# The next graph's layer norm spread over slots 39 to 45, a buffer of its own for tile 41, and one adjacency load between two groups of stack copies

## The edit

Tile 41 is copied to a part of `spare` (memory shared with `parts`) rather than to home 0 of `pt`, and its copies no longer wait for `av` of group 9. VectorE's copy of edge tile 6 (`SPARED`) stands ahead of the mask in slot 41. Of the next graph's front, the statistics of slot 39 are split over slots 39 and 40, the aggregation moves from slot 40 to 41, the shift from 40 to 42, ScalarE's four norms from slots 41 to 44 to slots 42 to 45, and GpSimd computes `rstd` after the last edge bias rather than before it. Node 5's adjacency is loaded after two of the four heads of the query stacks rather than after all four.

```diff
+ASIDE = HG * (SWAPPED[-1] + 1) + 1
...
     if g in SWAPPED:
         return h
-    return 3 + (g + 1) % 2 if h == 0 else h - 1
+    assert t != ASIDE
+    return 3 + (g + SWAPPED[-1]) % 2 if h == 0 else h - 1
...
+        def tile_home(t, c):
+            if t == ASIDE:
+                return spare[:, 2 + c, 0:HALF].rearrange("p (m n) -> p m n", n=P)
+            return pt[:, place(t), NT // 2 * c:NT // 2 * (c + 1), :]
...
-            def first_stacks(f, q):
+            def first_stacks(f, q, heads=range(HG)):
...
-                for head in range(HG):
+                for head in heads:
                     stack(head, q)
...
                     mask_adj(b + 1, 4, base)
-                    first_stacks(b + 1, 1)
+                    first_stacks(b + 1, 1, range(2))
                     mask_adj(b + 1, 5, base)
+                    first_stacks(b + 1, 1, range(2, HG))
                     mask_adj(b + 1, 6, base)
...
                 for t in range(NT):
-                    if later and t == NT - 1:
-                        front_rstd(b + 1)
                     edge_bias(o, t, base + t, NT * (b + 1))
+                if later:
+                    front_rstd(b + 1)
...
             def copy(b, t, first):
                 act.wait_ge(tr[0], len(PLAIN) * b + plain_before(t) + 1)
-                if t % HG and (t >= HG or not first):
+                if t % HG and t != ASIDE and (t >= HG or not first):
                     act.wait_ge(av, GROUPS * b + t // HG)
...
-                nc.scalar.copy(pt[:, place(t), 0:NT // 2, :], pT[0][:, :].rearrange("p (m n) -> p m n", n=P)
+                nc.scalar.copy(tile_home(t, 0), pT[0][:, :].rearrange("p (m n) -> p m n", n=P)
                                ).then_inc(pt_made[0], 1)
...
-                    if later and s in (41, 42, 43, 44):
-                        front_norm(b + 1, s - 41)
+                    if later and s in (42, 43, 44, 45):
+                        front_norm(b + 1, s - 42)
...
                 dve.wait_ge(tr[1], len(PLAIN) * b + plain_before(t) + 1)
-                if t % HG and (t >= HG or not first):
+                if t % HG and t != ASIDE and (t >= HG or not first):
                     dve.wait_ge(av, GROUPS * b + t // HG)
...
-                nc.vector.tensor_copy(pt[:, place(t), NT // 2:, :],
+                nc.vector.tensor_copy(tile_home(t, 1),
                                       pT[1][:, :].rearrange("p (m n) -> p m n", n=P)).then_inc(pt_made[1], 1)
...
                         if earlier and s == result_slot(t):
                             result(o, t, pG[bank("sum", t)])
+                    if earlier and s == EDGE + 4 + 4 * SPARED:
+                        edge_copy(o, SPARED)
                     if s + 2 < TILES:
                         mask(b, s + 2, not earlier, made)
...
                         t = (s - EDGE - 4) // 4
-                        edge_copy(o, t)
+                        if t != SPARED:
+                            edge_copy(o, t)
...
+                    if later and s == 42:
+                        front_shift(b + 1)
                     if s in TURNED:
...
-                    if later and s in (34, 38, 39):
-                        for n in {34: (3,), 38: (2,), 39: (0, 1)}[s]:
-                            front_stats(b + 1, n)
-                    if later and s == 40:
+                    if later and s in (34, 38, 39, 40):
+                        front_stats(b + 1, {34: 3, 38: 2, 39: 0, 40: 1}[s])
+                    if later and s == 41:
                         front_aggregate(b + 1)
-                        front_shift(b + 1)
...
-                            moving = pt[:, place(HG * g + h), m, :]
+                            moving = tile_home(HG * g + h, m // 4)[:, m % 4, :]
```

More of the change, by code:

```diff
@@ L609, in copy @@
                     act.wait_ge(tr[1], len(PLAIN) * b + plain_before(t) + 1)
-                    nc.scalar.copy(pt[:, place(t), NT // 2:, :], pT[1][:, :].rearrange("p (m n) -> p m n", n=P)
+                    nc.scalar.copy(tile_home(t, 1), pT[1][:, :].rearrange("p (m n) -> p m n", n=P)
                                    ).then_inc(pt_made[1], 1)
```

## The program it belongs to

```python
h = jnp.maximum(_layernorm(x, axis=-1), 0.0)
# layer 0: attention, 8 heads of 32
scores = jnp.einsum('bhnd,bhmd->bhnm', Q, K) * SCALE      # Q, K, V: h @ W.T + bias
scores = jnp.where(adj[:, None] == 0, -jnp.inf, scores)
out = jnp.einsum('bhnm,bhmd->bhnd', softmax(scores), V)   # then @ Wo.T + bo
x = x + out
h = jnp.maximum(_layernorm(x, axis=-1), 0.0)
# layer 1: four kinds of edges
e_k = leaky_relu(jnp.einsum('bid,bjd->bij', h * a_k[:, 0], h), 0.2)
scores = where(adj == k + 1, e_k, NEG_INF)                # k = 0 to 3
x = x + jnp.einsum('bij,bjd->bid', softmax(scores), h)
```

## Where the time went without the edit

| what | value |
|---|---|
| median of 3 runs | 3695.5 us (3694.56 to 3705.17) |
| the profiled execution's own time | 3700.19 us |
| its span | 3698.4 us |
| TensorE matmul busy | 3289.2 us, 89% |
| TensorE weight load busy | 2715.2 us, 73% |
| VectorE busy | 2818.1 us, 76% |
| ScalarE busy | 2448.6 us, 66% |
| GpSimd busy | 1112.7 us, 30% |
| mean granted TensorE clock | 0.972 of full |
| DMA queue of the transfers | 52.9% of 16 engines |

### Its profile

One profiled execution on the slowest core, in us unless ns is written; L12 is line 12 of the kernel. 1 busy time (PEld: TensorE's weight loads), 2 busy tenths in 40 slices (PEclk: granted clock), 3 DMA queues, 4 the chain that ended last, 5 costly groups with the idle time before them and its releaser, 6 DMA issues. The chain is left out here.

```text
span 3698.4 us, 96789 instructions
## 1 busy us (share of the span) xinstructions
PE 3289.2 (89%) x32304; PEld 2715.2 (73%) x32304; DVE 2818.1 (76%) x5398; ACT 2448.6 (66%) x4548; POOL 1112.7 (30%) x568
## 2 busy tenths in 40 slices
PE   5789989999998999999998998999999999998975
PEld 4577777777777787777777777777777777777854
DVE  4678777787878878777787878778787787877752
ACT  4677766767667677766767667676666767676641
POOL 1232323324223342322324233242322324232212
PEclk9899999999999999999999999999999999999987
DMA  5745546465454755546475454646545475554511
GB/s 132 207 123 156 159 124 180 127 197 139 134 168 122 206 136 167 153 122 173 128 209 144 130 170 125 194 130 177 150 130 166 123 212 143 156 160 113 157 33 39
DMA packets 331133, 546.84 MB, mean 148 GB/s; under 512 B 44480, under 2 KB 209600, under 8 KB 328384
## 3 DMA queue, kind: packets, MB, share of 16 engines
q1 hardware_dynamic: 330432, 538.36, 52.9%
HBM read 286.53 MB, written 134.22 MB: 114 GB/s over the span
## 5 line engine op out<-in xcount | busy, mean ns | idle before, releaser
L870 DVE CUSTOM_DVE_ANT_0 sm<-ps,bias 128x1024 f32<-128x1024 f32 x1024 | 1246.3, 1217 | 72.4 <-issue 28.5
L595 ACT ACTIVATE sm<-sm,mn 128x1024 f32<-128x1024 f32 x1024 | 1179.2, 1152 | 82.1 <-DVE mn L870 81.2
L1217 PE MATMUL pT<-ident,sm 128*128 128x128 f32 x6400 | 867.5, 279 | 147.3 <-ACT pt L606 111.0
L1217 PEld LDWEIGHTS pT<-ident,sm 128*128 128x128 f32 x6400 | 732.7, 142 | 327.6 <-ACT pt L606 159.7
L606 ACT COPY pt<-pT 128x512 f32<-128x512 f32 x800 | 465.1, 581 | 642.6 <-PE pT L1217 500.1
L522 POOL TENSOR_SCALAR gbias<-adj_half 128x512 bf16<-128x512 int32 x256 | 492.8, 1925 | 1195.3 <-DVE mn L993 906.4
L1205 PE MATMUL ps<-ks,qs 96*128 96x512 f32 x2048 | 752.5, 449 | 86.4 <-DVE mn L870 82.7
L505 POOL TENSOR_SCALAR bias<-adj_half 128x512 bf16<-128x512 int32 x256 | 492.5, 1924 | 785.6 <-DMA adj_half<-in_adj_dram 729.0
L894 DVE COPY pt<-pT 128x512 f32<-128x512 f32 x576 | 395.3, 686 | 267.0 <-PE pT L1217 200.9
L1236 PE MATMUL pG<-pt,v 128*32 128x128 f32 x16384 | 529.6, 284 | 26.3 <-DVE pt L894 19.6
L1236 PEld LDWEIGHTS pG<-pt,v 128*32 128x32 f32 x16384 | 456.0, 114 | 109.6 <-issue 87.7
(11 more groups left out here) (102 smaller groups left out, 3617.6 us busy)
## 6 DMA issues: line engine op xcount, KB each, us to landing
adj_half<-in_adj_dram SPq DMA_DIRECT2D x512, 256.0 KB, 3.6
bounce<-turned SPq DMA_DIRECT2D x896, 128.0 KB, 2.5
pt<-bounce SPq DMA_DIRECT2D x224, 512.0 KB, 4.6
ks<-parts SPq DMA_DIRECT2D x384, 128.0 KB, 2.6
qs<-parts SPq DMA_DIRECT2D x384, 128.0 KB, 2.8
x<-in_x_dram SPq DMA_DIRECT2D x16, 1024.0 KB, 5.8
out_dram<-x SPq DMA_DIRECT2D x128, 128.0 KB, 4.6
wqk<-ks SPq DMA_DIRECT2D x60, 256.0 KB, 4.7
```

Source lines behind the costliest of these rows:

```text
L595: nc.scalar.activation(sm[:, ring(t), :], sm[:, ring(t), :], ACT.Exp, scale=-1.0, bias=mn[:, t:t + 1], accum_out=den[:, t:t + 1]).then_inc ...
L870: nc.vector.tensor_tensor_reduce(out=sm[:, ring(t), :], in0=ps[t % 2][:, :], in1=bias[:, node, :], scale=1.0, scalar=3e38, op0=ALU.add, op ...
L1217: last = nc.tensor.transpose(pT[c][:, j * P:(j + 1) * P], sm[:, ring(t), m * P:(m + 1) * P], ident[:, :])
```

## A guess before measuring

TensorE, fed by the other engines, stands still in slots 40 to 42. 3.4 us a graph, 47 us over 14 graphs, plus about 4 us and a little clock, less a fifth: 3652 us, range 3630 to 3682 us.

## On the chip

Run time went down by 2.9%.

The kernel takes 3592.18 us (median of four runs, 3583.35 to 3594.18) against 3695.03 us before; the ratio is 0.9711, with a 95% interval of 0.9687 to 0.9735. That is 102.9 us less, 2.9%, where 43 us less was forecast.

A forecast was written before the change was run, and what follows sets the result against it.

The forecast's parts named there:

- The place and the chain of waits in slots 40 to 42: Slots 40 to 42: TensorE waits 1.15, 2.06 and 0.70 us for PSUM copies; the second and third waits go.
- 0.6 us of the first wait, from moving half of the statistics: TensorE's 1.15 us wait for VectorE's copy of tile 40 loses 0.6 us, as half the statistics leave slot 39.
- The load order counted as nothing: Adjacency load between the stacks: six copies move a few slots later, well ahead of their readers, counted as nothing.
- The clock as "a little more": After the pause in slots 40 to 42 the clock fell to 0.70 in one graph; a little more may come back.
- A fifth taken off for waits that would reappear: Slots 43 to 47, where ScalarE is nearly full: waits reappear there, so a fifth is taken off the gain.
- 47 us for slots 40 to 42 over 14 graphs: Slots 40 to 42: the waits removed come to 3.4 us a graph, 47 us over 14 graphs.
- 4 us for the first and last graph: First and last graph: they have a part of the gain, about 4 us more.
- The way in which it might have become slower: VectorE waits ahead of mask 43 and copy 42: about 1 us lost per graph, 3712 us; chance of slower 0.04.

## Looking back

### Why the prediction was right in direction and too small by more than half

The measured gain of 102.9 us has two separate causes. The larger is the next graph's norm, moved so that VectorE no longer stands 1.88 us for GpSimd's rstd ahead of a copy on which TensorE waits: alone this move brought the kernel from 3696.0 to 3631.2 us, 65 of the 102.9 us, and with the pause went the falls of TensorE's clock that followed it in 9 of 13 graphs. The second is the load of node 5's adjacency, issued ahead of half of the query stacks: alone it took 3667.8 us against 3696.5 us, 28.7 us less. The home of tile 41 adds some 7 us beside the norm, and the early copy of the edge tile nothing measurable beside it. Lengths of slots below are from the start of VectorE's mask in one slot to that in the next, as means over 13 graphs.

- **The place and the chain of waits in slots 40 to 42: right.** The prediction said that TensorE waits 2.06 us for the copy of edge tile 6, which is late because of rstd, and 0.70 us for the copy of tile 41, and that both go. After the change both sets of transposes start with no idle time ahead of them. With the norm alone the first wait is gone and the second, 0.71 us, still there; with the home alone it is the other way round. The waits in slots 40 to 46 shrank by 3.68 us a graph, where 3.4 us were forecast.
- **0.6 us of the first wait, from moving half of the statistics: wrong.** It fell from 1.15 to 0.97 us. VectorE's copy of tile 40 had then to wait 0.38 us for TensorE itself, whose sum over an edge tile reads the home that the copy writes. The statistics were only the nearer of two bounds.
- **The load order counted as nothing: this is the step that failed.** The prediction asked only whether the six copies that move back still come ahead of their readers. They do. It did not ask what the load that moves forward had been waiting for, and who waited for it: the twelve copies held SyncE for 8.90 us, the load stood behind them, ScalarE waited 1.83 us for it and TensorE 2.25 us. In slots 61 and 62 that was worth 2.80 us a graph, 1.26 us of waiting and the rest in graphs in which the clock then fell. The table of waits of the kernel before had a row for it, 58.3 us of ScalarE for the adjacency loads, which the prediction did not use. This step does not account for the whole miss: without the load order the change still measured 3623.85 us, 72.7 us less than before and below the forecast range, which began at 3630 us. The two steps that follow are the rest.
- **The clock as "a little more": mis-sized.** In 9 of 13 graphs of the kernel before, the clock fell after the pause in slots 40 to 42, at 1.56 us each; in 8 of 13 it fell again in slots 61 to 63. After the change it fell in neither. In the mean that is 1.09 us a graph in the first stretch, 15 us over 14 graphs where the forecast leaves about 2 us for it, and up to 1.53 us in the second, where the graphs with a fallen clock also waited longer. Behind a pause of 1.82 us in slot 17, which the change does not touch, it fell in 8 graphs after the change and in 2 before, and 0.24 us a graph went back there.
- **A fifth taken off for waits that would reappear: wrong.** None did in these slots. Slots 44 to 47 came out another 0.46 us shorter, and with the home of tile 41 alone they did so too, by 0.54 us (16.98 to 16.44). The shift in slot 42 waits 0.53 us for rstd, and the transposes around it start with no idle time.

By terms: the forecast had 47 us for slots 40 to 42 over 14 graphs and 4 us for the first and last graph, less a fifth, which with about 2 us for the clock makes 43 us. The trace shows 4.77 us a graph or 67 us in slots 40 to 46, of which 3.68 us or 52 us is waiting and 1.09 us or 15 us the clock. In slots 61 and 62 it shows 2.80 us or 39 us, less some 0.35 us a graph, 5 us, elsewhere. That is 101 us, beside 102.9 measured.

The way in which it might have become slower, with VectorE waiting for the edge transposes ahead of its mask, did not happen. With the early copy alone slot 41 did grow, from 5.13 to 5.73 us, but slot 42 shrank from 7.12 to 4.57 us.

### What to carry to other kernels

When an in-order engine waits for the answer of a slower one, look at what stands behind that wait in its stream: 1.88 us of VectorE for rstd cost TensorE 2.06 us, and putting other work between the question and the answer removed all of it. An issuing queue is such an engine too: twelve small copies ahead of one load delay it by their issue time (8.90 us here), so for each reordered transfer ask what the one that moves forward was holding up. Where TensorE's granted clock differs between otherwise equal turns of a loop, count the turns in which it fell, at every place of the turn: the pauses that went here took 17 falls in 13 graphs with them, and 6 more than before appeared behind a pause that had stayed.

### What the hardware showed that was not expected

- How much TensorE stood still in a stretch does not tell whether the clock falls. In slots 40 to 43 it was idle 3.21 us with the home of tile 41 alone, and the clock fell in 10 of 13 graphs; with the early copy alone it was idle 3.08 us, and the clock fell in none. The two differ in the longest single pause, 2.05 us against 1.15 us. That does not settle it either. TensorE's pause of 1.82 us in slot 17 is the same in every graph of every kernel here, and the clock fell around it in 2 of 13 graphs before and in 8 after. And with the home alone one pause of 3.00 us in slots 61 to 63 had no fall behind it. What decides is not shown.
- In the kernel before, the turns of the loop took 217.7 to 222.3 us with the same instructions, mostly by whether the clock fell at neither, one or both places. After the change they took 212.0 to 214.7 us.
- One issue of a stack copy of 128 KB mostly took SyncE some 0.63 us (3.71 us for six). In the twelve of 8.90 us one took 2.01 us. The copy itself landed 2.8 us after its issue, by the profile page's median. The Trainium skill, DMA: Bandwidth & Descriptors, in its section on the anatomy of one DMA, says that a semaphore wait happens on the issuing sequencer before dispatch; the trace agrees in so far as SyncE issued node 5's load only once it had come past the copies, so that whatever holds the queue there, a wait or an issue, holds the later loads too.
